# Attention with three single-head score banks, one ring of three PSUM banks for maxima and projections, and reciprocals on one row per head

**Trace summary.** How to read it: one execution, slowest core, us unless ns; L and a number is a source line. 1 busy time by engine, 2 the same in 40 slices (tenths; PEclk the granted TensorE clock), 3 DMA queues, 4 the chain that set the end, 5 groups by cost and what they waited for, 6 DMA issues and landing times.

```text
span 4451.8 us, 52743 instructions
## 1 busy us (share of the span) xinstructions
PE 3947.6 (89%) x20400; PEld 1509.9 (34%) x20400; DVE 2668.8 (60%) x4264; ACT 1550.7 (35%) x1783; POOL 1626.0 (37%) x907
## 2 busy tenths in 40 slices
PE   6887998888988889888898889988899888988889
PEld 4322443223432234322343224422243223432234
DVE  4776635756357664576545766367654676457652
ACT  1354213543125431254312542145411553124521
POOL 1466213652126631166301552036410563015620
PEclk9898999989999999999999999999999999999999
DMA  4231242301422024231231102300122001310112
GB/s 138 48 110 72 67 107 67 83 29 56 106 69 71 26 73 104 65 81 41 81 105 43 27 36 70 103 22 27 51 83 74 17 27 67 107 43 15 48 48 95
DMA packets 126870, 289.55 MB, mean 65 GB/s; under 512 B 14704, under 2 KB 54660, under 8 KB 125728
## 3 DMA queue, kind: packets, MB, share of 16 engines
q10 hardware_dynamic: 50944, 174.62, 12.1%
q1 hardware_dynamic: 75680, 111.57, 10.0%
HBM read 208.78 MB, written 36.20 MB: 55 GB/s over the span
## 4 chain that ended last, share of the span: by engine, by line
PE 75%; DVE 19%; issue 3%; ACT 1%; POOL 1%; DMA 1%; SPq 0%; DVEq 0%; ACTq 0%; POOLq 0%
PE ps L945 11%; PE ps L760 10%; PE ps L761 10%; PE ps L762 10%; PE ps L861 10%; DVE mcol L1438 9%; PE ps L926 8%; PE ps L795 6%; PE ps L960 5%; DVE dcopy L1455 2%; PE ps L812 2%; PE ps L776 1%; DVE mfin L1444 1%; ACT probs L1113 1%; DVE v_sb L1332 1%
## 5 line engine op out<-in xcount | busy, mean ns | idle before, releaser
L676 POOL TENSOR_TENSOR sums<-probs 128x1024 f32<-128x1024 f32 x480 | 1133.8, 2367 | 1959.0 <-ACT probs L1113 1199.2
L1438 DVE TENSOR_REDUCE mcol<-ps 128x1 f32<-128x512 f32 x2048 | 1311.8, 680 | 583.0 <-PE ps L861 573.7
L1113 ACT ACTIVATE probs<-ps 128x1024 f32<-128x1024 f32 x1024 | 1023.0, 1022 | 1109.6 <-PE ps L926 1062.8
L861 PE MATMUL ps<-ks,qs 97*128 97x512 f16 x2048 | 770.0, 407 | 184.5 <-DVE mcol L1438 175.9
L926 PE MATMUL ps<-qs,ks 98*128 98x512 f16 x2048 | 649.2, 401 | 37.1 <-ACT probs L1113 22.1
L1260 ACT ACTIVATE sums<-ps,cols 128x512 f32<-128x512 f32 x256 | 176.0, 688 | 1200.5 <-PE ps L762 1200.5
L945 PE MATMUL ps<-probs,v_sb 128*32 128x512 f32 x4096 | 589.5, 651 | 1.0 <-ACT probs L1113 1.0
L861 PEld LDWEIGHTS ps<-ks,qs 97*128 97x128 f16 x2048 | 182.6, 99 | 935.2 <-DVE mcol L1438 725.6
L1542 DVE CAST probs<-sums 128x512 f16<-128x512 f32 x256 | 127.3, 497 | 474.8 <-ACT sums L1260 474.7
L760 PE MATMUL ps<-aT,ring 128*128 128x512 f16 x1024 | 389.8, 381 | 5.1 <-ACT ocopy L1119 5.1
L760 PE MATMUL ps<-ring,probs 128*128 128x512 f16 x1024 | 388.2, 379 | 4.7 <-DVE probs L1543 4.7
(11 more groups left out here) (106 smaller groups left out, 3295.9 us busy)
## 6 DMA issues: line engine op xcount, KB each, us to landing
ring<-halves ACTq DMA_DIRECT2D x208, 512.0 KB, 3.3
qs<-hl SPq DMA_DIRECT2D x192, 128.0 KB, 4.0
ring<-halves SPq DMA_DIRECT2D x48, 512.0 KB, 6.0
ring<-in_weights ACTq DMA_DIRECT2D x39, 512.0 KB, 4.7
halves<-ring ACTq DMA_DIRECT2D x37, 512.0 KB, 2.9
ks<-hl SPq DMA_DIRECT2D x120, 128.0 KB, 4.3
probs<-in_x SPq DMA_DIRECT2D x8, 1024.0 KB, 7.1
ks<-in_x ACTq DMA_DIRECT2D x8, 1024.0 KB, 6.7
```

What stands on the lines that cost most here:

```text
L676: pool.tensor_tensor(sums[:, m % SUM_SLOTS, :, :], prob(u - 2), prob(u), ALU.add).then_inc(sum_set[0].sem, 1)
L861: pe.matmul(bank, qs[0:K_MAX, qc, h, P * qt:P * qt + P], ks[0:K_MAX, key_set(i, hh), key_head(i, hh, h), 512 * half:512 * half + 512], sta ...
L1113: act.activation(prob(u), ps[:, 2 * p:2 * p + 2, :], ACT.Exp).then_inc(exp_done.sem, 1)
L1438: dve.tensor_reduce(mcol[:, blk % 2, at_:at_ + 1], src, AX.X, ALU.max).then_inc(n_free, 1)
```

**Starting point.**

| what | value |
| --- | --- |
| time, median of three | 4454.16 us |
| the profiled execution: its time, its span | 4453.66 us, 4451.8 us |
| TensorE busy over the span | 3947.6 us (89%) |
| VectorE, ScalarE, GpSimd busy | 2668.8, 1550.7, 1626.0 us |
| chain that ended last, by engine | TensorE 75%, VectorE 19% |
| of it the maxima L1438, reciprocals L1455, last maximum L1444 | 9%, 2%, 1% |
| stretch 1100 to 1200 us (forward): TensorE busy, granted clock | 100.00 of 100 us, 1.00 |
| stretch 1400 to 1500 us (attention, layer 0) | 87.41 us, 0.93 |
| stretch 1500 to 1600 us (attention, layer 0) | 81.76 us, 0.88 |
| stretch 3000 to 3100 us (attention, layer 1) | 86.73 us, 0.98 |
| stretch 3100 to 3200 us (attention, layer 1) | 81.03 us, 0.91 |

**Task.**

```python
h = ada_norm(x, cond)                       # layer 0; layer 1 is alike, with gates
q, k, v = heads(h @ wq + bq), heads(h @ wk + bk), heads(h @ wv + bv)
q, k = rotary(q), rotary(k)
scores = einsum('bhqd,bhkd->bhqk', q, k) / sqrt(32)
scores = where(mask, scores, -inf)
attn = softmax(scores, axis=-1)
x = x + merge(einsum('bhqk,bhkd->bhqd', attn, v)) @ wo + bo
h = ada_norm(x, cond)
x = x + gelu(h @ w1 + b1) @ w2 + b2         # 512 -> 2048 -> 512
```

**Change tried.** The scores use banks 0, 1, 2 in a ring, one head each, and the exponentials are one head each. Banks 3, 6 and 7 form one ring in attention for maxima, projections, output tiles and norm transposes; in the forward part that ring is 6 and 7. A step that looks for maxima has four of them, in one block of eight four or five, set between its four scores (before, three to five). The transpose of the maxima stands at the end of the seventh step of a block (before: in the eighth, behind two scores). The column layout of the maxima is changed so that the last maximum is one reduction. The sums go by DMA from one row per head to a 32 x 64 tile, VectorE inverts that in one instruction, and two DMAs write it to DRAM and spread it back over the 128 partitions. In the forward part the second half of the output tiles and of the second norm stands one iteration later. The diff, cut to its core:

```diff
...
+SCORES = 2 * UNITS
+SCORE_BANKS, MAX_BANKS, LATER_BANKS = 3, (3, 6, 7), (6, 7)
 LAG, LAG_D = 4, 6
-O_AT, D_AT = 3, 5
 PROBS, SUM_SLOTS, SUMS = 6, 3, 64
-INVERT_AT, PIECES = 6, 6
+O_AT, D_AT, HI_AT, INVERT_AT = 7, 12, 27, 4
 RING = 6
 Q_CHUNKS = 2
 L0_CHUNKS, L1_CHUNKS = 24, 21
-MAX_AT = (4, 7, 9, 12, 14, 17, 19, 21, 22, 24, 25, 27, 28, 30, 32)
-MAX_AT_0 = (0, 3, 5, 8, 10, 13, 15, 17, 20, 22, 24, 26, 28, 30, 32)
+MAX_AT = (4, 6, 8, 10, 12, 14, 16, 18, 20, 22, 24, 26, 28, 30, 32)
+MAX_AT_0 = (0, 2, 5, 7, 9, 11, 14, 16, 18, 20, 23, 25, 27, 29, 32)
...
+def maxima_at(i, s):
+    return [("max", i, n, k) for u in (2 * s, 2 * s + 1) for n, k in max_step(u)]
+
+
+def rows_at(i, s):
+    return [("rows", i, s // 8 + 1)] if s % 8 == 6 and s < STEPS - 8 else []
+
+
 def narrow_attention(i, s):
 
-    blk = s // 8
-    keys = [("rows", i, blk + 1)] if s % 8 == 7 and blk < 7 else []
-    keys += [("max", i, n, k) for u in (2 * s, 2 * s + 1) for n, k in max_step(u)]
-    if s in (STEPS - 4, STEPS - 3):
-        c = 2 * (s - STEPS + 4)
-        keys += [("ln2", i, 0, c), ("ln2", i, 0, c + 1)]
-    return keys
+    maxima = maxima_at(i, s)
+    return maxima[0:2] + fills_of(i).get(s, []) + maxima[2:] + rows_at(i, s)
...
+def pass_through(key, banks):
+    bank = [b for b in recent_ if b in banks][0]
+    recent_.remove(bank)
+    recent_.append(bank)
+    NARROW[key], BANK[key], USER_BEFORE[key] = len(NARROW), bank, LAST_USER.get(bank)
+    LAST_USER[bank] = key
+    read_[by_scalar(key)] += 1
+    FREED[key] = (int(by_scalar(key)), read_[by_scalar(key)])
...
+            def inverse_in(i, blk):
+
+                sp.wait_ge(inv_part.sem, inv_part.at(i, blk + 1))
+                rows = inverses[blk % 2, :, :]
+                sp.dma_start(rows.rearrange("h (c k) -> (h c) k", k=64), inverse[:, :]).then_inc(inv_out.sem, 16)
+                sp.wait_ge(inv_out.sem, inv_out.at(i, blk + 1))
+                each = rows.rearrange("h (o d) -> h o d", o=1).broadcast_to([4, HD, D])
+                sp.dma_start(dcopy[:, :], each).then_inc(inv_set.sem, 16)
...
             def bank_free(key):
-                pos, bank, full, free = ring_of(key)
-                if pos >= 2:
-                    pe.wait_ge(*freed((WIDE_KEYS if key in WIDE else NARROW_KEYS)[pos - 2]))
-                return ps[:, bank, :]
+                before = USER_BEFORE[key]
+                if before is not None:
+                    pe.wait_ge(*freed(before))
+                if key in THIRD_FIRST and THIRD_FIRST[key] >= 1:
+                    pe.wait_ge(y_read.sem, y_read.at(THIRD_FIRST[key]))
+                return ps[:, BANK[key], :]
...
-            def scores(i, u):
-                hh, qc, g = block_of(u // 16)
-                kt, pair = u % 16 // 2, u % 2
-                if u % 16 == 0:
-                    pe.wait_ge(max_in.sem, max_in.at(i, u // 16 + 1))
-                before, p = unit_before(i, u), pair_of(i, u)
-                if before is not None:
-                    pe.wait_ge(exp_done.sem, exp_done.at(i, before + 1))
+            def score(i, w):
+
+                hh, qc, g = block_of(w // 32)
+                kt, h, bank = w % 32 // 4, 4 * g + w % 4, w % SCORE_BANKS
+                if w % 32 == 0:
+                    pe.wait_ge(max_in.sem, max_in.at(i, w // 32 + 1))
+                if w >= SCORE_BANKS:
+                    pe.wait_ge(exp_done.sem, exp_done.at(i, w - SCORE_BANKS + 1))
                 elif i >= 1:
-                    pe.wait_ge(y_read.sem, y_read.at(i - 1, 8 if p == 1 else 6))
-                if p == 1 and (before is None or before < u - 2):
-                    for key in wide_before(i, u // 2):
-                        pe.wait_ge(*freed(key))
-                for e in range(2):
-                    h = 4 * g + 2 * pair + e
-                    mm = pe.matmul(ps[:, 2 * p + e, :],
-                                   ks[0:K_EXP, key_set(i, hh), key_head(i, hh, h), P * kt:P * kt + P],
-                                   qs[0:K_EXP, qc, h, :], start=True, stop=True)
-                mm.then_inc(s_mm.sem, 1)
+                    pe.wait_ge(y_read.sem, y_read.at(i - 1, 5 + bank))
+                pe.matmul(ps[:, bank, :], ks[0:K_EXP, key_set(i, hh), key_head(i, hh, h), P * kt:P * kt + P],
+                          qs[0:K_EXP, qc, h, :], start=True, stop=True).then_inc(s_mm.sem, 1)
...
-                    keys = narrow_attention(i, s) if s < STEPS else []
-                    fills = WIDE_AT[i].get(s, [])
-                    one = 2 if fills else 1
                     if s < STEPS:
-                        scores(i, u)
-                    for key in keys[0:one]:
-                        narrow(key)
-                    for key, a, b in fills:
-                        if a == 0:
-                            wide_ready(i, s)
-                        fill(key, a, b if key[0] in ("wo", "mod") else min(b, a + 5))
-                    if s < STEPS:
-                        scores(i, u + 1)
-                    for key in keys[one:one + 1]:
-                        narrow(key)
+                        maxima, fills = maxima_at(i, s), FILLS[i].get(s, [])
+                        some(maxima[0:1])
+                        score(i, 4 * s)
+                        some(maxima[1:2])
+                        score(i, 4 * s + 1)
+                        for key in fills:
+                            fill(key, 0, 6 if key[0] in "kqv" else 12)
+                        some(() if fills else maxima[2:3])
+                        score(i, 4 * s + 2)
+                        for key in fills:
+                            if key[0] in "kqv":
+                                fill(key, 6, 12)
+                        some(maxima[2:3] if fills else maxima[3:4])
+                        score(i, 4 * s + 3)
+                        some(maxima[3:] if fills else maxima[4:])
                     if LAG <= u < UNITS + LAG:
                         values(i, u - LAG)
                     m = sum_of(max(u - LAG_D, 0))
                     if u >= LAG_D and u - LAG_D == sum_unit(m):
                         totals(i, m)
-                    for key in keys[one + 1:]:
-                        narrow(key)
-                    for key, a, b in fills:
-                        if key[0] not in ("wo", "mod"):
-                            fill(key, min(b, a + 5), b)
-
-            def wide_ready(i, s):
-
-                if i >= 1:
-                    pe.wait_ge(y_read.sem, y_read.at(i))
-                others = [v for v in range(2 * s) if pair_of(i, v) == 1]
-                if others:
-                    pe.wait_ge(exp_done.sem, exp_done.at(i, others[-1] + 1))
+                    some(rows_at(i, s))
...
-            def exps(i, u):
-                act.wait_ge(s_mm.sem, s_mm.at(i, u + 1))
-                if u >= PROBS:
-                    act.wait_ge(v_mul.sem, v_mul.at(i, (u - PROBS) // 2 + 1))
-                    act.wait_ge(*sum_done(sum_of(u - PROBS), i))
-                elif u == 4 and i >= 1:
-                    act.wait_ge(f2_mm.sem, f2_mm.at(i))
-                elif u == 0:
-                    act.wait_ge(n_full, NARROW["ln1", i, 1, C - 1] + 1)
-                p = pair_of(i, u)
-                act.activation(prob(u), ps[:, 2 * p:2 * p + 2, :], ACT.Exp).then_inc(exp_done.sem, 1)
+            def exps(i, w):
+                u, e = divmod(w, 2)
+                act.wait_ge(s_mm.sem, s_mm.at(i, w + 1))
+                if e == 0:
+                    if u >= PROBS:
+                        act.wait_ge(v_mul.sem, v_mul.at(i, (u - PROBS) // 2 + 1))
+                        act.wait_ge(*sum_done(sum_of(u - PROBS), i))
+                    elif u == 4 and i >= 1:
+                        act.wait_ge(f2_mm.sem, f2_mm.at(i))
+                    elif u == 0:
+                        act.wait_ge(n_full, NARROW["ln1", i, 1, C - 1] + 1)
+                act.activation(prob(u)[:, e, :], ps[:, w % SCORE_BANKS, :], ACT.Exp).then_inc(exp_done.sem, 1)
...
-                at_ = 16 * half + 4 * j + qt
                 src = bank_full(key)
-                dve.tensor_reduce(mcol[:, blk % 2, at_:at_ + 1], src, AX.X, ALU.max).then_inc(n_free, 1)
+                dve.tensor_reduce(mcol[:, blk % 2, 4 * j + qt, half:half + 1], src, AX.X, ALU.max).then_inc(n_free[0], 1)
 
             def max_rows(key):
                 _, i, blk = key
-                pos = NARROW[key]
-                dve.wait_ge(n_free, NARROW["max", i, blk, 31] + 1)
-                dve.tensor_tensor(mfin[:, :], mcol[:, blk % 2, 0:16], mcol[:, blk % 2, 16:32], ALU.max).then_inc(
-                    max_col.sem, 1)
+                dve.wait_ge(*freed(("max", i, blk, 31)))
+                dve.tensor_reduce(mfin[:, :], mcol[:, blk % 2, :, :], AX.X, ALU.max).then_inc(max_col.sem, 1)
                 src = bank_full(key)
                 if 8 * i + blk >= 1:
                     dve.wait_ge(max_in.sem, max_in.at(i, blk))
```

(121 more changed lines are left out.)

207 lines of the change are left out of this document (111 added, 96 removed).

**Estimate beforehand.** Attention was taken as bound by TensorE and VectorE's waits on it; gains of 80, 70, 15 and 15 us (180 us) less a 15 us ScalarE charge gave 165 us less, 4289 us, predicted as 4290 us, range 4180 to 4400 us.

**After the run.** Run time went down by 1.8%.

The changed kernel took 4373.14 us (median of four), the kernel before 4454.59 us beside it: a ratio of 0.9819, 95% interval 0.98 to 0.9838, so 81 us or 1.8% less. The range held the time; the gain is half of what was forecast.

The account below looks back on a forecast made before the run.

Parts of the forecast that it names:

- the reciprocals' new DMA route: Attention: the new DMAs have over a step to finish, only a pass's last block is near the path; no charge.
- VectorE's relief: Attention: six reciprocal pieces cost VectorE 249.1 us; most counted in the maxima's 80 us, 15 us added.
- what the prediction counted under the maxima: Attention: about 80 us of 117 us TensorE idle time before the maxima's matmuls given back, reciprocal delays mostly included.
- The third bank: Attention, maxima's matmuls: three banks instead of two, with four maxima a step, give back about 80 us of 117 us.
- the even spread: Attention: four maxima a step at 0.68 us each; shares the 80 us of gain with the third bank.
- 15 us for projection steps: Projection steps no longer fall back to one pair of score banks: 15 us gained.
- The block's end: Block ends in attention: wait for the last maximum and low clock after it, 145 us; half back, 70 us.
- ScalarE and three single score banks: Attention: single exponentials take 2.39 us a step instead of 2.04, 176 us more on ScalarE; 15 us charged.
- a ScalarE that sets the pace: Rival: score ring full every step, half of 176 us reaches the path, about 4540 us; slower overall given 0.08.

**Why the prediction was only half right.**

The prediction was 4290 us, 164 us less than before; the kernel took 4373 us, 81 us less. The gains that it named are real, and together larger than forecast. The step that failed is the one on the reciprocals' new DMA route: it said that the round of DMAs has over a step to finish and that only the last block of a pass stands near the path, and it charged nothing for it. That step cost 134 us.

**The main cause: the inverses come by DMA about two microseconds too late for where they are used.** A step of the changed kernel took 4.5 us on average. GpSimd was ready for the inverses 8.8 us after the start of the copy of the sums, so "over a step" was true, but the route needed 14.0 us, and that in seven blocks of eight, not only in the last. The prediction did not add up the legs. As means over the 56 blocks that are not the last of a pass they are: 0.6 us for the copy of the sums, 5.5 us from the issue of the DMA that takes them out to VectorE's reciprocal (3.9 us in the shortest cases; the rest is VectorE's program order), 0.5 us for the reciprocal, 2.1 us from the write to DRAM to the issue of the spread, which waits for it, and 5.1 us from there to the product. GpSimd waits for the inverses in program order, with the additions behind it; ScalarE waits for GpSimd (161.9 us for the product, 56.7 us in the kernel before), with the exponentials behind it; TensorE finds no free score bank. So TensorE stood idle 190.0 us before scores, against 37.1 us in the kernel before.

With the reciprocals back on VectorE, without the DMAs and with nothing else altered, the kernel took 4239.37 us, 134 us less. The product then started 12.1 us after the copy, ScalarE's wait for it was gone, and TensorE's idle time before scores fell to 72.6 us. In the eight attention parts TensorE's idle time fell from 288 to 209 us and its busy time from 2046 to 1986 us, at a granted clock of 0.961 instead of 0.924; so somewhat under half of the cost was the low clock behind the waits. With the DMA route kept and the product and finish moved later the kernel took 4263.99 us, 109 us less. The kernel before has the product at that later place: the change moved it two additions earlier, together with a route that made its input later. With both, later places and VectorE's reciprocals, it took 4291.74 us. So what costs is the pair, the DMA route at the early place; why the later places cost 52 us where the inverses come from VectorE is open.

The Trainium skill, "DMA: Bandwidth & Descriptors", section "Anatomy of one DMA — SWDGE (gpsimd) path", fits a DMA's time on GpSimd's path as about 2.0 us plus bytes over 436 GB/s, most of the fixed part being the receipt of the write, heaviest towards HBM. That gives, as an estimate from the page, about 2.0 us for a write of 8 KB and 2.6 us for a spread of 256 KB. This case's DMAs are issued by SyncE on a hardware queue, and the trace differs both ways: the write landed after 1.35 us in the median, and the spread took 5.1 us from its issue to the product. The measurement decides.

**VectorE's relief: right in kind, and small.** The prediction added 15 us for it beyond the maxima. With the product and finish at the later places, the DMA route is 28 us faster than six reciprocals on VectorE (4263.99 against 4291.74 us), for 190 us less VectorE time. Part of that may be what the prediction counted under the maxima: the waits for reductions differ by 43 us between the two.

**The third bank: right in kind, its own size not isolated.** The prediction took 117 us of idle time before the maxima's matmuls for attention and expected the third bank and the even spread to give back 80 us of it. In attention it was 136 us and fell to 40 us, while in the rest of the pass it rose from 48 to 64 us. That the whole fell by 80.2 us, 184.5 to 104.3 us, is therefore chance. Part of the fall seems only moved to the waits before scores: where those are shorter, this idle time in attention is longer again, 60 us with the later places and 96 us with the reciprocals back on VectorE. A ring of two banks for maxima and projections instead of three, at the later places, took 4469.46 against 4263.99 us, 205 us more, but that takes a bank from the projections and output tiles as well. All of the change without its DMA route is worth 212 us (4239.37 us, and 4451.71 us for the kernel before beside it), where the prediction's sum without the relief of VectorE came to 150 us. Its 15 us for projection steps were not isolated by any run.

**The block's end: right, under-sized.** Half of 145 us was expected back, pause and clock. The pause itself went from 112.4 us to 6.0 us over the 64 transposes, 106 us. The low clock did not go with it: the mean granted clock was 0.949 before and 0.946 after, with the new waits for the exponentials in its place. With the reciprocals back on VectorE, which takes most of those away, it is 0.967.

**ScalarE and three single score banks.** The prediction charged 15 us and named as its rival a ScalarE that sets the pace, at 4540 us. Single exponentials took 604 ns, so the sum of 2.4 us a step was right. ScalarE's busy time rose only from 1550.7 to 1618.2 us, not by 176 us, as neighbouring exponentials overlap in the trace. With the reciprocals back on VectorE TensorE still stands idle 72.6 us before scores, 35 us more than in the kernel before: a cost of the right kind, about twice the charge if all of it is put down to the ring, and no pace-setter.

**The forward part, not in the prediction.** It got 49 us longer. The change put GpSimd's last-bias additions behind the deviation of the next first norm, so that they ran beside VectorE's four normalisations, which in the forward part looked at then took 5.66 us instead of 1.9, and TensorE waited 5.79 us. With that order alone put back the kernel took 4347.37 us, 26 us less; by the traces the forward parts got 21 us shorter, 3 us each. The kernel before was not free of this either: 20 normalisations of another tile were as slow there, 32 in all in the changed kernel, 7 with the order put back. The rest of the 49 us was not isolated.

**What to carry to other kernels.**

When work is moved from an engine to a chain of DMAs, add up every leg, with the wait for the engines' program order and for other DMAs of the queue, and compare the sum with the moment at which an engine reads the result; an in-order engine that meets a late input holds back everything behind it, and the bill shows up two engines further on. Moving the consumer two additions later, or keeping the reciprocals where no DMA is needed, gave back 109 and 134 us here. How long the first engine waits says little: GpSimd waited 307.4 us for the inverses in the kernel of 4239.37 us and 229.6 us in that of 4263.99 us. Follow the wait to the engine that sets the time. Freeing an engine that is 60% busy can be worth little in itself: 190 us less VectorE time were worth 28 us.

**What the runs showed of the hardware.**

The same normalisation of 128 x 512 f32 on VectorE, from SBUF to SBUF, took 0.48 us each (1.92 us for four in a row) when GpSimd was quiet and 1.42 us each (5.66 us for four) while GpSimd added 128 x 512 f32 tiles. Of the 64 of one tile in the changed kernel, 28 ran beside such additions and took 1473 ns by their own records, where the 36 others took 542 ns. The Trainium skill, "GPSIMD Engine Reference", section "1. Specifications", says that GpSimd shares its SBUF interfaces with VectorE and contends with VectorE's instructions in a two-port mode or with two SBUF inputs; the trace agrees that the two contend, here by a factor of three; no run varied the mode. GpSimd's own additions took 1.44 us each there (11.51 us for eight).

A write of 8 KB from SBUF to DRAM on SyncE's queue landed after 1.35 us in the median of 64 blocks of the changed kernel, and after 3.5 to 7.0 us in the eight blocks where six DMAs of 128 KB had been issued on that queue just before; a few of the other blocks took up to 5.4 us.
